# Call orders of their own for iterations without recurrence steps, and another order in slots 9 to 12 with them

## The edit

In iterations without steps, PE, DVE and ACT each follow a list of their own, without `step()` and with all calls undivided. On PE some calls stand elsewhere than in the list with steps: `make_weights` and `project` come ahead of the second `project_k` instead of behind it, the second `make_weights` ahead of the second `turn_q`, `turn_k(i - 3, 1)` ahead of `values(i - 4, 3)`, and `project_q(i, 1)` ahead of `turn_k(i - 2, 1)` and `lins`. On DVE `residual(i - 5)` stands behind `invert(i - 4)`, and `normalise` behind `squares_q(i - 1)`. ACT's list has the order that it had. In iterations with steps only PE's slots 9 to 12 change, where `turn_probs`, `project_q`, `attend` and `score` are divided at other places. The lists of POOL and of the DMA queue stay.

```diff
+def steps_run(f):
+
+    return FIRST_ITERATION + FIRST_SLOT // STEPS_AN_ITERATION <= f <= FIRST_ITERATION + (FIRST_SLOT + T - 1) // STEPS_AN_ITERATION
...
     step, step_e = Steps(recur), Steps(recur_e)
     for f in range(LAST):
         i = 2 * f
+        if not steps_run(f):
+            contract(f - 4)
+            turn_probs(i - 5, 1)
+            attend(i - 5, 0)
+            values(i - 4, 0)
+            turn_q(i - 3, 0)
+            attend(i - 5, 1)
+            values(i - 4, 1)
+            turn_output(i - 5)
+            turn_q(i - 3, 1)
+            project_k(i - 2, 0)
+            make_weights(f - 1, 0)
+            project(f - 1)
+            project_k(i - 2, 1)
+            values(i - 4, 2)
+            rows(f - 3)
+            turn_k(i - 3, 0)
+            turn_k(i - 3, 1)
+            values(i - 4, 3)
+            y_rows(f - 1)
+            score(i - 3, 0)
+            turn_probs(i - 4, 0)
+            project_q(i - 1, 0)
+            project_q(i - 1, 1)
+            attend(i - 4, 0)
+            turn_probs(i - 4, 1)
+            score(i - 3, 1)
+            values(i - 3, 0)
+            attend(i - 4, 1)
+            values(i - 3, 1)
+            y_back(f - 1)
+            project_k(i - 1, 0)
+            project_k(i - 1, 1)
+            turn_output(i - 4)
+            b_rows(f - 1)
+            values(i - 3, 2)
+            turn_q(i - 2, 0)
+            back(f - 3)
+            values(i - 3, 3)
+            turn_k(i - 2, 0)
+            make_weights(f - 1, 1)
+            turn_q(i - 2, 1)
+            b_back(f - 1)
+            gates(f - 3)
+            project_q(i, 0)
+            score(i - 2, 0)
+            project_q(i, 1)
+            turn_k(i - 2, 1)
+            lins(f - 3)
+            score(i - 2, 1)
+            turn_probs(i - 3, 0)
+            continue
         step.begin(f)
         step_e.begin(f)
         step()
@@ -895,21 +958,19 @@
         step_e()
         y_rows(f - 1)
         score(i - 3, 0)
+        step()
         turn_probs(i - 4, 0)
-        step()
-        project_q(i - 1, 0, 0)
         step_e()
-        project_q(i - 1, 0, 1)
-        project_q(i - 1, 1)
-        step()
-        attend(i - 4, 0, 0)
+        project_q(i - 1, 0)
+        project_q(i - 1, 1, 0)
+        step()
+        project_q(i - 1, 1, 1)
         step_e()
-        attend(i - 4, 0, 1)
+        attend(i - 4, 0)
+        step()
         turn_probs(i - 4, 1)
-        step()
-        score(i - 3, 1, 0)
         step_e()
-        score(i - 3, 1, 1)
+        score(i - 3, 1)
         step()
...
     step = Steps(recur)
     for f in range(LAST):
         i = 2 * f
+        if not steps_run(f):
+            centre(i - 4, 0)
+            finish(f - 4)
+            centre(i - 4, 1)
+            rotate_q(i - 2, 0)
+            rotate_q(i - 2, 1)
+            row_sums(i - 4)
+            invert(i - 4)
+            residual(i - 5)
+            squares_q(i - 2)
+            rotate_k(i - 2, 0)
+            rotate_k(i - 2, 1)
+            statistics(f - 3)
+            y_statistics(f - 1)
+            squares_k(i - 2)
+            norms(i - 2, 0)
+            norms(i - 2, 1)
+            y_root(f - 1, 0)
+            rotate_q(i - 1, 0)
+            rotate_q(i - 1, 1)
+            y_root(f - 1, 1)
+            largest(i - 3)
+            centre(i - 3, 0)
+            y_normalise(f - 1)
+            centre(i - 3, 1)
+            squares_q(i - 1)
+            normalise(f - 3)
+            b_statistics(f - 1)
...
+            multiply(f - 3)
+            largest(i - 2)
+            continue
         step.begin(f)
         step()
...
     for f in range(LAST):
         i = 2 * f
+        if not steps_run(f):
+            take_probs(i - 5, 0)
+            take_probs(i - 5, 1)
...
+            evacuate(f - 1)
+            keep_made(f - 1, 0)
+            square_k(i - 2)
...
+            take_k(i - 2, 0)
+            keep_made(f - 1, 1)
+            take_b_back(f - 1)
+            take_q(i - 2, 1)
+            gelu(f - 3)
...
+            continue
         step_g.begin(f)
         step.begin(f)
```

More of the change, by code:

```diff
@@ L390, in fetched_of, with beside_steps @@
     return (FETCHED[n] + 1) // 2
+def steps_run(f):
+    return FIRST_ITERATION + FIRST_SLOT // STEPS_AN_ITERATION <= f <= FIRST_ITERATION + (FIRST_SLOT + T - 1) // STEPS_AN_ITERATION
+def beside_steps(n):
+    return steps_run(n // 2 + 1)
 def added_at(t):
@@ L418, in begin @@
         assert self.slot in (0, STEPS_AN_ITERATION), self.slot
+        assert steps_run(iteration), iteration
         self.iteration, self.slot = iteration, 0
@@ L897, in tensor_program @@
         score(i - 3, 0)
+        step()
         turn_probs(i - 4, 0)
+        step_e()
+        project_q(i - 1, 0)
+        project_q(i - 1, 1, 0)
         step()
-        project_q(i - 1, 0, 0)
+        project_q(i - 1, 1, 1)
         step_e()
-        project_q(i - 1, 0, 1)
-        project_q(i - 1, 1)
+        attend(i - 4, 0)
         step()
-        attend(i - 4, 0, 0)
+        turn_probs(i - 4, 1)
         step_e()
-        attend(i - 4, 0, 1)
-        turn_probs(i - 4, 1)
-        step()
-        score(i - 3, 1, 0)
-        step_e()
-        score(i - 3, 1, 1)
+        score(i - 3, 1)
         step()
@@ L1260, in vector_program @@
         i = 2 * f
+        if not steps_run(f):
[26 more added lines that the diff above has]
+            b_statistics(f - 1)
+            residual(i - 4)
+            rotate_k(i - 1, 0)
+            b_root(f - 1, 0)
+            b_root(f - 1, 1)
+            b_normalise(f - 1)
+            rotate_k(i - 1, 1)
+            row_sums(i - 3)
+            invert(i - 3)
+            squares_k(i - 1)
+            norms(i - 1, 0)
+            norms(i - 1, 1)
+            multiply(f - 3)
+            largest(i - 2)
+            continue
         step.begin(f)
@@ L1568, in scalar_program @@
         i = 2 * f
+        if not steps_run(f):
+            take_probs(i - 5, 0)
+            take_probs(i - 5, 1)
+            take_values(i - 4, 0)
+            take_q(i - 3, 0)
+            take_output(i - 5)
+            exponent(i - 4)
+            take_values(i - 4, 1)
+            take_q(i - 3, 1)
+            evacuate(f - 1)
+            keep_made(f - 1, 0)
+            square_k(i - 2)
+            take_values(i - 4, 2)
+            take_k(i - 3, 0)
+            take_rows(f - 3)
+            take_values(i - 4, 3)
+            take_y_rows(f - 1)
+            take_k(i - 3, 1)
+            take_probs(i - 4, 0)
+            square_q(i - 1)
+            take_probs(i - 4, 1)
+            take_values(i - 3, 0)
+            take_output(i - 4)
+            take_values(i - 3, 1)
+            take_y_back(f - 1)
+            exponent(i - 3)
+            take_b_rows(f - 1)
+            square_k(i - 1)
+            take_values(i - 3, 2)
+            take_q(i - 2, 0)
+            scale(f - 3)
+            take_values(i - 3, 3)
+            take_k(i - 2, 0)
[3 more added lines that the diff above has]
+            gelu(f - 3)
+            take_k(i - 2, 1)
+            square_q(i)
+            continue
         step_g.begin(f)
```

## The program it belongs to

```python
x = L0_attn_x                                      # 2 x 1024 x 128, float32
x = x + 0.5 * _L0_ffn_ref(_layernorm(x), ...)       # six layers, below
x = x + _L0_attn_ref(_layernorm(x), ...)            # a recurrence of 1024 steps
x = x + 0.5 * _L0_ffn_ref(_layernorm(x), ...)       # the same six layers again
x = x + 0.5 * _L1_ffn_ref(_layernorm(x), ...)       # 20 experts, the best 2
x = x + _L1_attn_ref(_layernorm(x), ...)            # full attention
x = x + 0.5 * _L1_ffn_ref(_layernorm(x), ...)

# _L0_ffn_ref: DEPTH 6, 16 heads of 64, windows of 32
for i in range(DEPTH):
    x = attn_layer(shift_tokens(x), ...) + x        # q, k normed and rotated; a window sees
                                                    # itself and the window before it
    x = ffn_layer(shift_tokens(x), ...) + x         # layer norm, a * gelu(gate) @ W2

# _L0_attn_ref, one step of the recurrence
i_t = sigmoid(xi_t + h @ Wih); f_t = sigmoid(xf_t + h @ Wfh)
g_t = tanh(xg_t + h @ Wgh);    o_t = sigmoid(xo_t + h @ Woh)
c_t = f_t * c + i_t * g_t
n_t = f_t * n + i_t * exp(g_t @ Weg + beg)
h_t = o_t * (c_t / n_t)
```

## The kernel as it stood

| | before |
|---|---|
| time, median of 3 runs | 5085.97 us (5084.06 to 5090.41) |
| profiled execution: its time, its span | 5081.34 us, 5079.5 us |
| busy over the span: PE, DVE, ACT, POOL | 89%, 83%, 62%, 47% |
| PE busy from 400 to 700 us (no steps) | 282.92 of 300 us |
| PE busy from 1200 to 1500 us (steps) | 270.12 of 300 us |
| PE busy from 4100 to 4400 us (no steps) | 290.79 of 300 us |
| first and last tanh of the recurrence | 991.5 and 3763.3 us |

### Its profile

How to read it: one execution, slowest core, us unless ns; L and a number is a source line. 1 busy time by engine, 2 the same in 40 slices (tenths; PEclk the granted TensorE clock), 3 DMA queues, 4 the chain that set the end, 5 groups by cost and what they waited for, 6 DMA issues and landing times. The chain is left out here.

```text
span 5079.5 us, 213254 instructions
## 1 busy us (share of the span) xinstructions
PE 4531.3 (89%) x87219; PEld 2878.5 (57%) x87220; DVE 4219.3 (83%) x12640; ACT 3144.7 (62%) x8203; POOL 2389.4 (47%) x2240
## 2 busy tenths in 40 slices
PE   5999999998899899988889989989889999997878
PEld 3666666655555555555555555555556666664454
DVE  5888888888888888888888888888888888885847
ACT  3666666666676666666666666767556666664030
POOL 5666666544444444433344444444336666662000
PEclk9999999999999999998999999999989999998889
DMA  3110111001000000000010000100001000000000
GB/s 130 37 39 8 41 41 42 25 22 30 9 29 21 21 20 18 31 7 23 7 30 21 21 20 18 31 8 31 18 25 33 23 30 29 23 8 12 0 10 12
DMA packets 106859, 127.80 MB, mean 25 GB/s; under 512 B 55014, under 2 KB 87480, under 8 KB 98872
## 3 DMA queue, kind: packets, MB, share of 16 engines
q1 hardware_dynamic: 105788, 114.34, 7.2%
q10 hardware_dynamic: 124, 0.03, 0.0%
HBM read 91.28 MB, written 23.07 MB: 23 GB/s over the span
## 5 line engine op out<-in xcount | busy, mean ns | idle before, releaser
L638 PE MATMUL banks<-Wvo,xq 128*32 128x256 f32 (+1 forms) x9216 | 853.3, 465 | 55.1 <-ACT Vw L1423 26.0
L1709 POOL TENSOR_TENSOR t<-t 128x1024 f32<-128x1024 f32 x192 | 453.9, 2364 | 844.8 <-DVE t L1029 844.8
L1716 POOL TENSOR_TENSOR t<-t 128x1024 f32<-128x1024 f32 x192 | 453.3, 2361 | 785.3 <-DVE t L1029 785.3
L1423 ACT COPY Vw<-banks 128x512 f32<-128x512 f32 x768 | 449.4, 585 | 279.2 <-PE banks L638 272.9
L1724 POOL TENSOR_TENSOR t<-t,rnorm 128x1024 f32<-128x1024 f32 x192 | 365.2, 1902 | 438.2 <-DVE rnorm L94 436.4
L1024 DVE TENSOR_TENSOR t<-banks,rl 128x1024 f32<-128x1024 f32 x384 | 468.7, 1220 | 93.4 <-ACT sq L1378 52.7
L536 PEld LDWEIGHTS banks<-h,lent 128*32 128x32 f32 x8192 | 173.4, 109 | 655.6 <-DVE h L1010 601.1
L1344 ACT ACTIVATE z<-banks 128x2 f32<-128x2 f32 x1024 | 176.7, 173 | 549.8 <-PE banks L536 544.8
L536 PE MATMUL banks<-h,lent 128*32 128x2 f32 x8192 | 251.6, 182 | 244.8 <-DVE h L1010 242.0
L1029 DVE TENSOR_TENSOR t<-banks,rl 128x1024 f32<-128x1024 f32 x384 | 466.7, 1215 | 0.0
L1404 ACT COPY KT<-banks 64x512 f32<-64x512 f32 x768 | 445.2, 580 | 30.6 <-PE banks L597 18.1
(11 more groups left out here) (344 smaller groups left out, 10396.9 us busy)
## 6 DMA issues: line engine op xcount, KB each, us to landing
Wqk<-in_L_ffn_Wqkv SPq DMA_DIRECT2D x24, 1024.0 KB, 5.2
Wvo<-wvo_kept SPq DMA_DIRECT2D x18, 1024.0 KB, 5.7
rl<-tables SPq DMA_DIRECT2D x24, 512.0 KB, 4.4
W<-in_L_ffn_W SPq DMA_DIRECT2D x24, 341.0 KB
tables<-tables SPq DMA_DIRECT2D x6, 1024.0 KB, 8.5
wvo_kept<-Wvo SPq DMA_DIRECT2D x6, 1024.0 KB, 5.7
v_kept<-Vw SPq DMA_DIRECT2D x24, 256.0 KB, 2.5
Vw<-v_kept SPq DMA_DIRECT2D x24, 256.0 KB, 2.7
```

The source lines that it names most:

```text
L638: last = pe.matmul(vp[WIN * hq:WIN * hq + WIN, x], c.xq[n % 4][:, WIN * w:WIN * w + WIN], c.Wvo[stage % 2][:, hq, x], start=True, stop=True)
L1423: act.copy(c.Vw[b][:, (NW * t + w) % RING, :], vp).then_inc(s.v_ready, 1)
L1709: pool.tensor_tensor(t1, t1, t2[:, :], ALU.add).then_inc(s.q_sum, 1)
L1716: pool.tensor_tensor(t1, t1, t2[:, :], ALU.add).then_inc(s.k_sum, 1)
```

## A guess before measuring

PE was taken to bound the kernel, though waiting at times for banks or operands. 13 us without steps and 4 us with steps made 17 us off 5086, so 5069 us, 8 in 10 between 5038 and 5092.

## Timing with the edit

New time over old: 0.9856, so faster.

The changed kernel takes 5015.92 us (median; 5011.47 to 5017.32), against 5088.19 us for the kernel before in the same comparison: ratio 0.9856, 95% interval 0.9839 to 0.9873, faster by 1.4%. The prediction was 5069 us, between 5038 and 5092.

The account below looks back on a forecast made before the run.

Parts of the forecast that it names:

- the wait of PE's `back` for VectorE's `residual` stays: PE's 0.58 us wait in every 37.9 us iteration was to remain and take back some of the saving behind make_weights.
- the order of that chain is kept: The chain from project_q through VectorE to residual, ahead of back, was said to keep its order.
- undividing alone brings nothing: On PE, a values call took 1.07 us as sixteen 256-column matmuls and 1.04 us as eight of 512.
- PE's moved calls in iterations without steps: Half of project_k (0.95 us) or turn_q (0.5 us) behind make_weights was to cover PE's idle time; 13 us saved.
- 20 us covered behind `make_weights`: Of about 30 us of PE idle in all, the new order was to cover 20 us; 13 us counted as saved.
- The mechanism named: make_weights directly ahead of values, or of gates awaiting ScalarE's bank, leaves PE idle 12.4 and 9.7 us in 800 us.
- the 19 that were counted: Iterations that make weights: 19 by the prediction, some 12 of them in the 800 us looked at.
- the sum over slots: PE's slots 9 and 12 with steps: perhaps 0.35 us saved, 0.28 given back; 0.07 us in each of 50 iterations, 4 us.
- The rival of the forecast: lins 0.95 us later delays VectorE's multiply for contract, slot 12 gives back more: about 5101 us; slower given 0.14.

## Review

### Why the prediction was right in its sign and too small

The change was forecast to save 17 us and saved 72 us: 5016 us, below the range of 5038 to 5092 us. A plain iteration below is one without steps and without weights to make.

- **The main cause was missed: VectorE's `normalise` no longer starts beside POOL's `norm_k`.** The prediction said that the wait of PE's `back` for VectorE's `residual` stays, as "the order of that chain is kept". It is not kept: `normalise` and `squares_q` change places, and this is the step that failed. Before, `normalise` started beside POOL's 1.9 us `norm_k` and its first instruction took 2.0 us; behind `squares_q` it takes 0.90 us. `residual` comes 1.1 us earlier in the chain, and PE's 0.59 us wait in the iterations without steps is gone. With `normalise` alone put back ahead of `squares_q` the changed kernel took 5046 us, 30 us more; with POOL's `norm_k` alone shortened, and no call moved, the kernel before took 5050 us, 36 us less. A plain iteration changes by 0.79 and 0.72 us in them. By the medians that is two fifths to a half of the measured gain.
- **That undividing alone brings nothing fits, but was not tried alone.** A plain iteration with PE's old order takes 35.67 us undivided, and 35.69 us divided in the kernel before with POOL's `norm_k` shortened; these two differ in VectorE's list and POOL's work as well.
- **PE's moved calls in iterations without steps did what was forecast, and were worth more because that wait went.** Of 20 us covered behind `make_weights`, the forecast gave 7 us back to the wait of `back`, and so counted 13 us. In the kernel that keeps the wait (`normalise` put back) the iterations without steps are 14.5 us shorter than before: close to the forecast. Without the wait the moved calls are worth more: with them put back the kernel took 5039 us, 23 us more. The mechanism named was right: idle time ahead of `values` and `gates` fell from 22.1 to 8.8 us between 300 and 1100 us, and is 22.6 us with the calls put back. (Weights are made in 15 iterations, not in the 19 that were counted.) What was not forecast is 0.24 us in every plain iteration. Most of it lies where the two `turn_k` calls now stand together: from the first of them to the call that follows both and the `values` call beside them it was 2.17 us (4152.18 to 4154.35 in the kernel before) and is 1.95 us (4134.66 to 4136.61 after).
- **In iterations with steps the sum over slots was right, and what follows from it was missed.** A slot is the stretch of calls from one step of the recurrence to the next; there are 21 in an iteration, counted from 1. Forecast were 0.35 us saved in slot 9 and 0.28 us given back in slot 12; measured were 0.46 and 0.37 us on average (medians 0.35 and 0.24 us). But the forecast ended at slot 12. In the kernel before, PE is idle for about a third of slots 11 to 13 (busy 5.03 of 7.40 us in the iteration that was looked at), and in seven iterations with steps its clock is at half in slot 14, which then takes 3.5 to 4 us in place of 2.2 us. With the fuller slot 12 none of these seven is left, and slot 14 alone is 12.9 us shorter in sum. With slots 9 to 12 put back the kernel took 5039 us, 23 us more; with 0.9 us of repeated work added to PE's idle time in slots 11 and 13 of that kernel it took 5021 us. Idle time there lets the clock fall in some iterations, not in all; which ones stays open.
- **The rival of the forecast, that later `lins` starves `contract`, did not show.** In the whole changed kernel the matmuls of `contract` wait for VectorE 1.6 us in sum, in 2 of 96 iterations (1.7 us in three before).

The three parts, put back one at a time, cost 30, 23 and 23 us, 76 us in sum against the 72 us measured. The shares are not exact. In the profiles, putting back `normalise` costs 35 us and putting back the moved calls 19 us in the iterations without steps, where alone these kernels differ from the changed one; their iterations with steps, whose calls are the same, are 13 us shorter, with the clock's falls in other iterations. VectorE's moved `residual(i - 5)` and ScalarE's undivided calls were not tried alone; with `normalise` put back, the 0.19 us left in a plain iteration is all that they and PE's list bring together while the wait of `back` stands.

### What to carry to other kernels

Two orders of the same instructions on one engine are not equal if one of them runs beside a long instruction of another engine that holds it up: read the duration of each instruction where it stands (here 0.33 to 2.03 us for the same `tensor_scalar`), not its median, and look at what VectorE and POOL do at the same time. Where an engine waits for another at a fixed place in each iteration, follow the chain behind the wait through every reordered call before calling it unchanged. Idle time of PE beside the critical path can cost later, if its clock falls just ahead of dense work: here slot 14 then took 3.5 to 4 us in place of 2.2 us.

### What the runs showed of the hardware

- An SBUF-to-SBUF `tensor_scalar` of VectorE, 128x128 in float32, takes 0.33 us at the least and up to 2.03 us when a 1.9 us `tensor_tensor` of POOL on SBUF, 128x1024, starts with it; it then ends 0.08 to 0.09 us after POOL's instruction. Not every instruction of POOL does this: the second of the pair, 4165.86 to 4166.20 us, took 0.34 us beside POOL's copy of 64x128 (4165.80 to 4166.09 us). By the records the held-up one had even started first, at 4163.92 us, at the end of one POOL instruction, and yet waited for the next one of 4163.95 us.
- PE's granted clock fell from 2.4 to 1.2 GHz behind a stretch in which PE was busy for 5.32 of 7.70 us and never idle for longer than 1.01 us at once, and held behind one with 6.23 of 7.70 us. The Trainium skill (TensorE: Matmul & The Clock Gate, Part 1) names the same two levels and ties them to PE's activity, which agrees. The same idle time did not bring a fall each time (in 31 of 48 iterations it did not). More work on PE in its idle time made the kernel 18 us faster.
